# A two-layer graph network with an edge network: the last dense node pass laid between the edge network's gathers and scatters

### What does this kernel compute?

```python
h = relu(layernorm(x))
y = h
for i in range(2):                                   # GAT layers, every node also has an edge to itself
    g = relu(graph_norm(y))                          # over all nodes
    xl, xr, ee = g @ Wl[i], g @ Wr[i], ea @ We[i]    # 4 heads x 64 channels
    logits = (leaky_relu(xl[src] + xr[dst] + ee) * att[i]).sum(-1)
    alpha = segment_softmax(logits, dst)
    y = segment_sum(xl[src] * alpha, dst).mean(heads) + gat_bias[i]
x = x + y + h
h = relu(layernorm(x))
e = relu(batch_norm(concat(h[src], ea64) @ W1a + b1a)) @ W2a + b2a     # edges
mean = segment_mean(e, dst)
n = relu(batch_norm(concat(h, mean) @ W1b + b1b)) @ W2b + b2b          # nodes
return x + n
```

### Which lines change?

The base pass also forms x + T0 and writes it to a table, XT. While the two softmaxes run, GpSimd gathers the source rows of XT for all edges (18 chunks of 50 in the first, 32 in the second), and they are stored in the order of the edges. The second `gat_values` adds to them the source node's base term of the second layer, from the source channels that it holds. The edge network then gathers only rows of DY behind it, adds the two and normalises the rows itself, edge by edge. `dense_final`, `edge_hidden` and `edge_means` become one stage, `edge_network`, whose two loops (gathers, then scatters) run in slots of one chunk; the 66 units of the dense pass are assigned to these 107 slots, and h times the first half of W1b is formed there too and stored (`node_zb`). What GpSimd centred in the dense pass, VectorE centres. `node_hidden` reads that and the means and projects the means alone. In `gat_logits` one pair of buffers is gone: VectorE writes its result in place, and ScalarE waits for the logits' product before it writes that buffer again.

```diff
+ZCOLS = NSUB * SUB // 2 * P + TAIL
+EARLY, MORE = 18, 8
+NB = SUP // SUB
...
-                gather_edges(nc, block, held, m)
+            with ExitStack() as w, programs(nc) as (block, held):
+                gather_edges(nc, block, held, m, w)
...
-        with programs(nc) as (block, held):
-            dense_final(nc, block, held, a, m)
-        with ExitStack() as hidden, programs(nc) as (block, held):
-            m["ZE"] = hidden.enter_context(nc.sbuf_tensor("edge_z", [C, EP], F32))
-            edge_hidden(nc, block, held, a, m)
-            meet(nc, held, "edges", block.sync, block.tensor, block.scalar, block.vector, block.gpsimd)
-            norm_coefficients(nc, block, held, m, "bn1", a["g1"], a["be1"], None, chunks=NCH)
-            meet(nc, held, "norm_edges", block.sync, block.tensor, block.scalar, block.vector, block.gpsimd)
-            edge_means(nc, block, held, m)
         with ExitStack() as w, programs(nc) as (block, held):
-            m["ZN"] = w.enter_context(nc.sbuf_tensor("node_z", [P, NSUB * SUB // 2 * P + TAIL], F32))
+            edge_network(nc, block, held, a, m, w)
+        with ExitStack() as w, programs(nc) as (block, held):
+            m["ZN"] = w.enter_context(nc.sbuf_tensor("node_z", [P, ZCOLS], F32))
...
+        @block.sync
+        def _(sp):
+            for s in range(NSUP + 1):
+                (p, t), k = ((TAIL, 1) if s == NSUP else (P, SUP)), s % 2
+                if s >= 2:
+                    sp.wait_ge(kept[k], 16 * (s // 2))
+                sp.dma_start(XX[k][0:p, 0:t, :], rows(a["x"], s)).then_inc(fetched[k], 16)
+                if s:
+                    sp.wait_ge(joined, s)
+                    sp.dma_start(rows(m["XT"], s - 1), XX[1 - k][:, :, :]).then_inc(kept[1 - k], 16)
+            sp.wait_ge(joined, NSUP + 1)
+            sp.dma_start(rows(m["XT"], NSUP), XX[NSUP % 2][0:TAIL, 0:1, :]).then_inc(kept[NSUP % 2], 16)
+            for k in range(2):
+                sp.wait_ge(kept[k], 16 * (NSUP // 2 + 1))
+            sp.sem_inc(m["xt_ready"], 1)
...
+                p, t = (TAIL, 1) if tail else (P, SUP)
+                dve.wait_ge(loaded[k], 16 * i + 16)
+                dve.wait_ge(fetched[k], 16 * i + 16)
+                nc.vector.tensor_tensor(XX[k][0:p, 0:t, :], XX[k][0:p, 0:t, :], X[k][0:p, 0:t, :], ALU.add).then_inc(joined, 1)
...
+        pool.wait_ge(m["xt_ready"], 1)
+        more(pool)
+def more_gathers(nc, held, m, ctx, stage, first, last):
+    XG = [ctx.enter_context(nc.sbuf_tensor(f"{stage}_rows{k}", [P, CT, C], F32)) for k in range(MORE)]
+    landed = sems(held, nc, stage, *[f"landed{k}" for k in range(MORE)])
+    kept = sems(held, nc, stage, *[f"kept{k}" for k in range(MORE)])
+    m["more_count"] = last - first
+    def gather(pool):
+        for n, c in enumerate(range(first, last)):
+            k = n % MORE
+            if n >= MORE:
+                pool.wait_ge(kept[k], 16 * (n // MORE))
+            for j in range(CT):
+                pool.indirect_dma_start(XG[k][:, j, :], None, m["XT"][:, :],
+                                        bass.IndirectOffsetOnAxis(ap=m["gidx"][:, c * CT + j, 0:1], axis=0)).then_inc(landed[k], 16)
+    def keep(sp, n):
+        k, c = n % MORE, first + n
+        sp.wait_ge(landed[k], 16 * CT * (n // MORE + 1))
+        sp.dma_start(m["XTS"][:, c * CT:(c + 1) * CT, :], XG[k][:, :, :]).then_inc(kept[k], 16)
...
+    m["more_keep"], m["more_finish"] = keep, finish
+    return gather
...
                 t = c * CT + j
                 pool.indirect_dma_start(m["G"][i % AHEAD][:, j, :], None, m["T"][1][:, :],
                                         bass.IndirectOffsetOnAxis(ap=m["gidx"][:, t, 0:1], axis=0)).then_inc(landed[k], 16)
+        more(pool)
...
                 for f in range(2):
                     act.wait_ge(zs, 2 * i + f + 1)
                     if i >= 2:
-                        act.wait_ge(apart, 2 * (i - 2) + f + 1)
+                        act.wait_ge(logit, i - 1)
                     nc.scalar.activation(RS[i % 2][:, f, :], z_bank[i % 2][f][:, :], ACT.Relu,
                                          bias=m["eem"][:, f:f + 1]).then_inc(rs, 1)
...
                     dve.wait_ge(rs, 2 * i + f + 1)
                     dve.wait_ge(ze, 2 * i + f + 1)
-                    if i >= 2:
-                        dve.wait_ge(logit, i - 1)
-                    nc.vector.scalar_tensor_tensor(D[i % 2][:, f, :], z_bank[i % 2][f][:, :], 0.0, RS[i % 2][:, f, :],
+                    nc.vector.scalar_tensor_tensor(RS[i % 2][:, f, :], z_bank[i % 2][f][:, :], 0.0, RS[i % 2][:, f, :],
                                                    ALU.max, ALU.subtract).then_inc(apart, 1)
...
+        @block.sync
+        def _(sp):
+            for n in range(NCH - 38 if b else 0, m["more_count"]):
+                m["more_keep"](sp, n)
+            m["more_finish"](sp)
...
+                else:
+                    if c >= RING:
+                        sp.wait_ge(kept[k], 16 * (c // RING))
+                    sp.dma_start(XB[k][:, :, :], m["XTS"][:, c * CT:(c + 1) * CT, :]).then_inc(fetched[k], 16)
...
+            def found(c):
+                if c >= 2:
+                    pe.wait_ge(based, c - 1)
+                for j in range(CT):
+                    t = c * CT + j
+                    last = nc.tensor.matmul(pass_bank[c % 2][:, j * C:(j + 1) * C], HT[0:C, t * P:(t + 1) * P],
+                                            m["wmean"][0:C, 0:C], start=True, stop=True)
+                last.then_inc(founded, 1)
...
+            def base(c):
+                k = c % RING
+                dve.wait_ge(founded, c + 1)
+                dve.wait_ge(fetched[k], 16 * (c // RING + 1))
+                nc.vector.tensor_tensor(XB[k][:, :, :], pass_bank[c % 2][:, 0:CT * C].rearrange("p (t c) -> p t c", c=C),
+                                        XB[k][:, :, :], ALU.add).then_inc(based, 1)
...
+        if not onward:
+            @block.scalar
+            def _(act):
+                for c in range(NCH):
+                    act.wait_ge(based, c + 1)
+                    act.dma_start(m["XBS"][:, c * CT:(c + 1) * CT, :], XB[c % RING][:, :, :]).then_inc(kept[c % RING], 16)
+                for k in range(RING):
+                    act.wait_ge(kept[k], 16 * (-(-(NCH - k) // RING)))
...
+def first_slot(u):
+    return 13 * u // 10
+def settled_slot(s):
+    return first_slot(min(NSUP * NB, NB * s + NB - 1)) + 2
+def second_slot(u):
+    s = u // NB
+    if s == NSUP:
+        return second_slot(u - 1)
+    return max(settled_slot(s) + 3 + 6 * (u - NB * s) // 5, second_slot(u - 1) if u else 0)
...
+def edge_network(nc, block, held, a, m, ctx):
...
+    RING, DEEP = 4, 3
+    LAST = NCH + 3
+    W = SUB // 2 * P
+    STEPS, UNITS = NSUP + 1, NSUP * NB + 1
...
+    def node_loads(sp, slot):
+        for s in range(STEPS):
+            if max(0, first_slot(NB * s) - 4) == slot:
+                (p, t), k = shape(s), s % 2
+                if s >= 2:
+                    sp.wait_ge(n_turned, NB * (s - 1))
+                    sp.wait_ge(n_centred, s - 1)
+                    sp.wait_ge(n_kept[k], 16 * (s // 2))
+                for to, table in ((XD, m["XT"]), (DY, m["DY"]), (T1, m["T"][1])):
+                    sp.dma_start(to[k][0:p, 0:t, :], of(table, s)).then_inc(n_loaded[k], 16)
+    def node_stores(sp, slot):
+        for s in range(STEPS):
+            if settled_slot(s) + 1 == slot:
+                (p, t), k = shape(s), s % 2
+                sp.wait_ge(n_summed, min(NB * s + NB, UNITS))
+                sp.dma_start(of(m["XA"], s), XD[k][0:p, 0:t, :]).then_inc(n_kept[k], 16)
...
+    def node_turns(pe, slot):
+        for u in range(UNITS):
+            s, q = u // NB, u % NB
+            if first_slot(u) + 1 == slot:
+                p, w = flat(u)
+                pe.wait_ge(n_hidden, u + 1)
+                if u:
+                    pe.wait_ge(n_summed, u)
...
+                for j in range(0 if s == NSUP else SUB // 2):
+                    last = nc.tensor.matmul(base_bank[:, j * P:(j + 1) * P], HC[u % 2][:, j * P:(j + 1) * P], m["wmean"][:, :],
+                                            start=True, stop=True)
+                last.then_inc(n_mixed, 1)
+            if first_slot(u) == slot:
+                pe.wait_ge(n_loaded[s % 2], 48 * (s // 2 + 1))
+                if u:
+                    pe.wait_ge(n_hidden, u)
...
+                for j in range(0 if s == NSUP else SUB // 2):
+                    two = T1[s % 2][:, q * SUB + 2 * j:q * SUB + 2 * j + 2, :].rearrange("p t c -> p (t c)")
+                    last = nc.tensor.transpose(first_bank[:, j * P:(j + 1) * P], two, m["ident"][:, :])
+                last.then_inc(n_turned, 1)
+    def node_products(pe, slot):
+        for u in range(UNITS):
+            s, q = u // NB, u % NB
+            if second_slot(u) + 1 == slot:
+                p, w = flat(u)
+                pe.wait_ge(h_lifted, u + 1)
+                if u:
```

(290 more changed lines are left out.)

655 lines of the change are left out of this document (216 added, 439 removed).

### What did one profiled run look like?

The page is one execution under the profiler, slowest core; times in us unless marked ns, Lnnn a source line. Parts: engine busy times, 40 slices in busy tenths (PEclk is TensorE's granted clock), DMA queues, the critical chain, the costliest instruction groups (busy, mean ns, idle before and its releaser), DMA issues. The chain is left out here.

```text
span 2795.2 us, 25524 instructions
## 1 busy us (share of the span) xinstructions
PE 1682.2 (60%) x6368; PEld 897.6 (32%) x6368; DVE 1342.1 (48%) x1694; ACT 805.7 (29%) x1214; POOL 1508.6 (54%) x1477
## 2 busy tenths in 40 slices
PE   2317898663699935999647772444255533335965
PEld 2317533221233323333212221434111123333655
DVE  8743343213666625666565552888411133332556
ACT  3304565332000002888400000322122211112544
POOL 7677777771377757772027773111477747772000
PEclk8659999886799956999869896666566655557988
DMA  5537432222355344332134433777222210113547
GB/s 209 187 84 265 158 88 77 58 58 40 114 149 153 121 120 128 95 96 78 60 100 139 132 116 149 284 296 308 95 53 52 53 21 29 32 34 118 197 162 264
DMA packets 163439, 347.24 MB, mean 124 GB/s; under 512 B 48368, under 2 KB 80184, under 8 KB 163216
## 3 DMA queue, kind: packets, MB, share of 16 engines
q1 hardware_dynamic: 94670, 210.10, 22.7%
q10 hardware_dynamic: 21970, 83.44, 8.3%
q0 software_dynamic: 46704, 52.62, 8.0%
HBM read 239.15 MB, written 112.69 MB: 126 GB/s over the span
## 5 line engine op out<-in xcount | busy, mean ns | idle before, releaser
L906 POOL DMA_INDIRECT edge_channels<-table_x,gidx x400 | 380.9, 952 | 137.9 <-issue 136.6
L1409 POOL DMA_INDIRECT table_dy<-gv_out,sidx x200 | 196.5, 983 | 229.4 <-DVE gv_out L1362 170.4
L1409 POOL DMA_INDIRECT table_x<-gv_out,sidx x200 | 196.5, 983 | 160.3 <-ACT gv_out L1392 103.7
L1308 PE MATMUL bank<-gv_weighted,wout 128*64 128x512 f32 x400 | 213.0, 659 | 69.6 <-DVE gv_weighted L1347 69.6
L1409 POOL DMA_INDIRECT table_mean<-em_out,sidx x200 | 201.4, 1007 | 88.0 <-issue 62.0
L927 POOL DMA_INDIRECT gs_rows<-table_x,gidx x200 | 200.9, 1004 | 79.7 <-issue 57.8
L1023 PE MATMUL bank<-edge_channels,wself 128*128 128x512 f32 x400 | 219.6, 676 | 26.0 <-DVE gl_apart L1141 21.9
L1630 POOL DMA_INDIRECT eh_gathered<-table_h,gidx x200 | 188.8, 944 | 70.9 <-issue 62.4
L1031 PE MATMUL bank<-gl_difference,wedge 80*128 80x512 f32 x400 | 198.3, 618 | 0.0
L1141 DVE SCALAR_TENSOR_TENSOR gl_apart<-bank,gl_self 128x512 f32<-128x512 f32 x200 | 136.1, 690 | 128.3 <-PE bank L1031 124.6
L1775 PE MATMUL bank<-w2a,em_summed 65*128 65x65 f32 x400 | 91.8, 421 | 174.7 <-DVE em_summed L1749 174.7
(11 more groups left out here) (242 smaller groups left out, 3467.9 us busy)
## 6 DMA issues: line engine op xcount, KB each, us to landing
gv_alpha<-alpha_row SPq DMA_DIRECT2D x400, 128.0 KB
h_sum<-in_x SPq DMA_DIRECT2D x13, 960.0 KB, 4.7
table_x<-h_out ACTq DMA_DIRECT2D x13, 960.0 KB, 3.7
gb_rows<-table_x ACTq DMA_DIRECT2D x13, 960.0 KB
table_x<-gb_next ACTq DMA_DIRECT2D x13, 960.0 KB
ts_rows<-table_x ACTq DMA_DIRECT2D x13, 960.0 KB, 4.7
df_second<-table_x SPq DMA_DIRECT2D x13, 960.0 KB
df_first<-table_x SPq DMA_DIRECT2D x13, 960.0 KB
```

The source lines that it names most:

```text
L906: pool.indirect_dma_start(m["HT"][:, at:at + C], None, m["T"][0][:, :], bass.IndirectOffsetOnAxis(ap=m["gidx"][:, t, side:side + 1], axis= ...
L1308: last = nc.tensor.matmul(unit_bank[c % 2][0:C, :], m["wout"][:, f, :], V[c % 2][:, f, :], start=f == 0, stop=f == 1)
L1409: pool.indirect_dma_start(table[:, :], bass.IndirectOffsetOnAxis(ap=m["sidx"][:, t:t + 1], axis=0), OE[k][:, j, :], None, bounds_check=N - ...
```

### What were the times without the change?

| | |
|---|---|
| time, median of 3 runs | 2799.78 us |
| time of the profiled execution | 2796.79 us |
| its span | 2795.2 us |
| busy: PE, DVE, ACT, POOL | 1682.2, 1342.1, 805.7, 1508.6 us |
| mean granted TensorE clock | 0.774 |

### Did it help?

The kernel now needs 3.4% less time.

The kernel takes 2704.75 us (median of 4 runs, 2703.7 to 2706.07) against 2800.12 us (median of 4 runs, 2798.95 to 2800.71): the ratio is 0.966, with a 95% interval of 0.9643 to 0.9677. It became 95 us faster, and 200 us had been forecast; the time lies above the range.

A forecast was written before the change was run, and what follows sets the result against it. The prediction took the dense pass as VectorE-bound and the edge network as paced by GpSimd's gathers and scatters. It summed 2800 - 280 - 40 + 70 + 15 + 35 = 2600 us, range 2530 to 2680.

The forecast's parts named there:

- The sign: Whole kernel: it ends faster, given 0.95, with same at 0.01 and slower at 0.04.
- The dense pass as a stage goes: -280 us: Dense node pass before the edge network: removed as a stage, saving 280 us.
- The work moved into the two loops costs 70 us there: Edge network's gather and scatter loops: VectorE's work fits on average, but bursts and in-order waits cost 70 us.
- its strongest rival: Both loops: VectorE, ScalarE, TensorE wait every slot, about 10 us instead of 5.2; about 2880 us; slower overall given 0.04.
- The gathers keep their pace of 259.7 us: Edge network: GpSimd's gathers, 259.7 us with their issue gaps, set the pace along with the scatters.
- 200 more gathers nearly fit into GpSimd's idle time before the value scatters: +15 us: Softmaxes: extra gathers, about 1.3 us each, nearly fit into idle times of 103.7 and 170.4 us, costing 15 us.
- The sum in the base pass, the logits' tighter buffers and the extra products: +35 us: Base pass, logits and second value scatters: the added sum, tighter buffers and extra products together cost 35 us.
- The projection pass falls to DMA's pace: -40 us: Last projection pass: loses half its TensorE work and falls to DMA's pace, saving 40 us.

### Why was the prediction wrong?

The sign was right and the size was half: 95 us gained where 200 were forecast. The main cause is that the loop that scatters the edges' means was bound by a chain through three engines, not by VectorE's load. For each chunk of edges ScalarE applies the relu, VectorE's scan sums along the edges of a node, TensorE multiplies the sums and GpSimd scatters the result; the units of the dense pass run in between. ScalarE's program has the relu of the next chunk behind its copies for the units of this slot; these wait for the units' products on TensorE, which stand behind the product of this chunk, which waits for its scan. So scan, products, copies and relu follow one another, mostly 7 to 8 us for a chunk where GpSimd needs 5.2 us, as the last chunks show, which have no units beside them. The loop took 356.8 us, against 263.4 us before. With only the relu moved one slot ahead, and all work still done, it took 286.9 us and the kernel 2627.02 us instead of 2704.75 us: 78 of the missing 105 us, 70 of them in this loop.

Point by point:

- *The dense pass as a stage goes: -280 us.* Right: the stretch between the second layer's last scatter and the first gather went from 288.4 to 13.3 us, -275 us.
- *The work moved into the two loops costs 70 us there, because VectorE has about 470 us of work in 560 us.* This is the step that failed. The loops and what lies between them gave back 164 us (38 in the gathers, 33 between the loops, 93 in the scatters). The 70 us had been put down without a working. VectorE's work from the first gather to the last scatter came to 383 us in 705 us, less than the 470 assumed (its scalings of nodes, 65.0 us in the dense pass, took 28.3 us here), and the loss was still more than twice as large. Adding up busy times answers whether an engine is full, and VectorE was not (138.26 of 298 us in the scatter loop); it says nothing on the length of a chain within one slot. "In-order waits between engines" stood in the prediction as a reason for the 70 us, and its strongest rival, that VectorE, ScalarE and TensorE wait for each other in every slot, was the mechanism at work, at 7 to 8 us a slot in one loop instead of 10 us in both. The 2880 us that it gave for this rival do not follow from its own terms: with 400 us in place of the 70 its sum is 2930 us.
- *The gathers keep their pace of 259.7 us.* Wrong. That sum holds 8.5 us of idle time before the first gather; from first to last the gathers took 251.2 us, and in the changed kernel 289.5 us. All of these 38 us lie within GpSimd's own instructions (mean 1133 instead of 944 ns; idle time between them 62.9 instead of 62.4 us). An indirect DMA that begins within a VectorE instruction with two SBUF inputs ends only after it: all 45 gathers over 1.00 us began within one. With the three wide ones of a node step replaced by reductions of the same size, which read one tensor, the mean gather took 1005 ns, the loop 263.5 us and the kernel 2670.54 us. The Trainium skill states on the page "SBUF — State Buffer", in "Who interferes with whom": "A DVE instruction with two SBUF inputs contends with a GpSimd instruction that reads SBUF", and that a reduction never contends on this chip. The trace agrees in both: a gather took 2.01 us within the centring and 0.94 us within a reduction as long. The same section tells of a probe in which a `tensor_tensor` did not stall a DMA. Here all 14 gathers that began within the wide additions and centrings, which are such instructions, took 1.77 to 2.93 us, and the measurement decides.
- *200 more gathers nearly fit into GpSimd's idle time before the value scatters: +15 us.* Too small. From the softmax's last VectorE instruction to the first scatter 39.8 and 49.0 us pass, against 21.7 and 20.7 us before, together +46 us, and without these gathers (with rows of the same size loaded in linear order in their place) the kernel took 2645.77 us, 59 us less. The idle times (103.7 and 170.4 us) were taken as free, but the gathers (98 and 176 us from first to last) also have to land and be stored before SyncE issues the loads of the value stage, and the second set took 1.38 us each rather than 1.3.
- *The sum in the base pass, the logits' tighter buffers and the extra products: +35 us.* About right in sum: from the start to the second layer's last scatter the kernel lost 84 us, and 38 us remain when the 46 us are taken off. Without the extra gathers 30 us remained there, 27 of them before the first layer's scatters. The three were not tried one by one. But in that run the first layer's edge gathers end 25 us later than in the kernel before, and 20 of these are in 13 gathers that begin within the new sum of the base pass, a VectorE instruction with two SBUF inputs again.
- *The projection pass falls to DMA's pace: -40 us.* Too small, and for a reason that the trace does not bear out: the stretch behind the last scatter lost 65 us. The pass moves 322 GB/s, where the kernel before moved 167 GB/s, but from 2532 to 2594 us VectorE, which adds the stored product and takes the statistics, is busy for 61.85 of 62 us, while DMA's share is 0.84. It fell to VectorE's pace; whether DMA or TensorE (59.81 us busy) would have allowed a faster one was not tried.

With the measured terms the sum is 2800 - 275 - 65 + 164 + 46 + 38 = 2708 us, near the measured 2704.75 (the terms are from single executions). The loops' term was 94 us too small and that of the extra gathers 31 us; that the last pass gained 25 us more than forecast made up for part of it, by luck.

### What carries over to other kernels?

When work is laid into the gaps of a loop, write down for one slot the order of each engine's program and follow the chain from an instruction to its own next turn; only if that chain is shorter than the pace of the bound engine do busy times decide. Whatever starts the next turn belongs ahead of the filler work in its engine's program, a slot early where the buffers allow it. Beside GpSimd's indirect DMAs, look for VectorE instructions with two SBUF inputs: an indirect DMA that begins within one waits out its end. Count idle time as free only up to where the filler's result has to be back.

### What did the runs show of the hardware?

- An indirect DMA of GpSimd, 0.94 us alone, took 1.77 to 2.93 us when it began within a VectorE instruction of 2.16 us with two SBUF inputs (all 20 such gathers of the changed kernel's gather loop); it ended 0.81 to 0.83 us after that instruction. Within a reduction of 2.15 us it took 0.94 us, and so it did within an addition of one SBUF and one PSUM tensor.
- With less VectorE work beside them the gathers did not get faster in proportion: without any node unit they took 1097 ns on average, more than the 1005 ns with reductions in the wide instructions' place. What counts is how many of the gathers begin within an instruction with two SBUF inputs, and how long it still runs: without the units 68 were lengthened, to at most 1.47 us, with the reductions 36, to at most 1.45 us, in the changed kernel 45, to as much as 2.93 us. So the phase of the two programs has its part in it.
- The scaling of 128 x 1920 elements took 5.22 us in 12 of the 13 full steps of the kernel before's dense pass, and 2.16 us in the edge network of the changed kernel. Each of the 12 began 0.20 us after a centring of 3.40 us by GpSimd, which reads SBUF too, and ended 2.01 to 2.02 us after it; the thirteenth met only the centring of the tail (0.28 us) and took 2.16 us. So VectorE seems to wait in its turn for a GpSimd instruction that began first; no run changed this alone.
